# Routing and scattering the first mixture-of-experts layer of an audio tower as a software pipeline over chunks

**Profiler page.** One profiled execution on the slowest core, in us unless ns is written; L12 is line 12 of the kernel. 1 busy time (PEld: TensorE's weight loads), 2 busy tenths in 40 slices (PEclk: granted clock), 3 DMA queues, 4 the chain that ended last, 5 costly groups with the idle time before them and its releaser, 6 DMA issues. The chain is left out here.

```text
span 2317.1 us, 36812 instructions
## 1 busy us (share of the span) xinstructions
PE 1686.2 (73%) x11081; PEld 1193.5 (52%) x11081; DVE 934.8 (40%) x2528; ACT 717.3 (31%) x1791; POOL 593.0 (26%) x718
## 2 busy tenths in 40 slices
PE   3699996275797553999347756878787848987693
PEld 2355553132364343999334444677674314646683
DVE  1156663655353342222387565322453311642100
ACT  0345553023553200444102300222224324650051
POOL 0000000000010142222460037760762730211324
PEclk8789997686855655999758855999998979555596
DMA  1290000320000202777210001799994100000282
GB/s 39 92 273 1 2 2 10 113 98 1 5 2 4 59 19 57 221 226 227 84 35 1 8 21 45 245 343 303 306 369 142 44 19 1 2 1 9 101 255 77
DMA packets 252803, 223.69 MB, mean 97 GB/s; under 512 B 26179, under 2 KB 230693, under 8 KB 252568
## 3 DMA queue, kind: packets, MB, share of 16 engines
q1 hardware_dynamic: 184242, 149.49, 21.5%
q0 software_dynamic: 19712, 40.01, 5.5%
q10 hardware_dynamic: 48704, 32.38, 4.5%
HBM read 165.26 MB, written 57.44 MB: 96 GB/s over the span
## 5 line engine op out<-in xcount | busy, mean ns | idle before, releaser
L2940 POOL DMA_INDIRECT slots_in<-moe2x_xtok,moe2x_slot x144 | 149.9, 1041 | 84.1 <-issue 43.6
L3074 PE MATMUL moe2x_bank<-moe2x_xT,moe2x_w 128*128 128x128 f32 x1056 | 139.1, 287 | 40.7 <-issue 37.9
L3074 PEld LDWEIGHTS moe2x_bank<-moe2x_xT,moe2x_w 128*128 128x128 f32 x1056 | 128.1, 198 | 49.5 <-issue 36.5
L1782 PE MATMUL expert_y_ps<-expert_w,expert_hid 128*90 128x128 f32 x1024 | 122.4, 273 | 0.0
L1814 ACT ACTIVATE expert_hid<-expert_hid_ps,moe_b1T 128x180 f32<-128x180 f32 x256 | 84.0, 411 | 121.5 <-PE expert_hid_ps L1770 121.5
L1782 PEld LDWEIGHTS expert_y_ps<-expert_w,expert_hid 128*90 128x90 f32 x1024 | 113.2, 158 | 0.1
L3297 DVE COPY moe2x_xT<-moe2x_bank 128x512 f32<-128x512 f32 x66 | 45.6, 691 | 156.3 <-PE moe2x_bank L3062 156.3
L567 POOL TENSOR_TENSOR h<-h,lstm_h1T 128x64 f32<-128x64 f32 x45 | 20.9, 464 | 341.4 <-DVE lstm_h1T L543 341.4
L282 ACT ACT_TABLE_LOAD x12 | 15.4, 1283 | 289.0 <-PEq L80 289.0
L2950 POOL DMA_INDIRECT moe_got<-slots_out,moe_slot_back x72 | 77.5, 1076 | 91.0 <-DMA slots_out<-moe2x_y 69.3
L2798 POOL DMA_INDIRECT moe_got<-slots_out,moe_slot_back x72 | 77.7, 1079 | 73.8 <-SPq L60 52.2
(11 more groups left out here) (573 smaller groups left out, 3890.1 us busy)
## 6 DMA issues: line engine op xcount, KB each, us to landing
moe2x_w<-in_L_ffn_W SPq DMA_DIRECT2D x198, 192.0 KB
expert_w<-in_L_ffn_w SPq DMA_DIRECT2D x128, 256.0 KB, 3.5
slots_in<-zeros SPq DMA_DIRECT2D x1, 16896.0 KB, 61.9
moe2x_rows<-slots_in SPq DMA_DIRECT2D x66, 256.0 KB, 6.4
slots_out<-moe2x_y ACTq DMA_DIRECT2D x66, 256.0 KB
moe2x_w<-in_L_ffn_W ACTq DMA_DIRECT2D x66, 192.0 KB
sink_gates<-gate_rows SPq DMA_DIRECT2D x6, 1920.0 KB, 8.1
experts_w<-in_L_ffn_W SPq DMA_DIRECT2D x16, 514.0 KB
```

The lines of the kernel that those rows point to most:

```text
L1782: mm = pe.matmul(out, hid[p][:, f, s * HC:(s + 1) * HC], w2[g][:, f, :], start=(f == 0), stop=(f == HID - 1))
L2940: pool.indirect_dma_start(out=slots_in, out_offset=bass.IndirectOffsetOnAxis(ap=slot[:, j, t:t + 1], axis=0), in_=xtok[:, j, :], in_offset ...
L3074: mm = pe.matmul(up_ps[p][f][:, b * P:(b + 1) * P], w[r][:, b, f * P:(f + 1) * P], xT[p][:, b * P:(b + 1) * P], start=True, stop=True)
```

**Timings so far.**

- median of 3 runs: 2326.38 us (2321.43 to 2328.9)
- the profiled execution's own time: 2318.58 us
- its span in the trace: 2317.1 us
- mean granted TensorE clock: 0.77 of full speed
- busy: PE / DVE / ACT / POOL: 73% / 40% / 31% / 26%

**Computes.**

```python
x2 = layernorm(x, ln2_g, ln2_b).reshape(B * S, H)
C = CAP_FACTOR * (T * TOP_K // E)
probs = jax.nn.softmax(x2 @ wr, axis=-1)
gate_v, gate_i = jax.lax.top_k(probs, TOP_K)
gate_v = gate_v / jnp.sum(gate_v, axis=-1, keepdims=True)
ef = gate_i.reshape(-1)
gf = gate_v.reshape(-1)
oh = jax.nn.one_hot(ef, E, dtype=x2.dtype)
pos = jnp.sum((jnp.cumsum(oh, axis=0) - oh) * oh, axis=1).astype(jnp.int32)
keep = (pos < C).astype(x2.dtype)
posc = jnp.minimum(pos, C - 1)
tok = jnp.repeat(x2, TOP_K, axis=0) * keep[:, None]
buf = jnp.zeros((E, C, H), x2.dtype).at[ef, posc].add(tok)
h = jax.nn.gelu(jnp.einsum('ech,ehf->ecf', buf, w1) + b1[:, None, :])
y = jnp.einsum('ecf,efh->ech', h, w2) + b2[:, None, :]
ys = y[ef, posc] * (gf * keep)[:, None]
moe_out = ys.reshape(T, TOP_K, H).sum(axis=1).reshape(B, S, H)
```

**Modification.** The hardware loop is unrolled into Python functions. On TensorE the logits and transposes of chunk i + 1 (`route`) stand ahead of the counting matmuls of chunk i (`positions`); on VectorE the choice of chunk i + 1 (`choose`) stands ahead of the slots of chunk i (`places`). Buffers that two chunks hold at once are paired by i % 2. The experts are ranked by the logits themselves and not by their softmax; the two weights are made once for all chunks at the end, from the two best logits. The running count of a chunk, kept before as a total in PSUM added to `seen`, becomes a sum within each partition (`upto`), which a matmul with ones adds to the counts of the next chunk. The copy of the tokens out of PSUM goes from VectorE to ScalarE, the copy of the tokens ahead of their transposes is dropped, and the slots for the scatter are announced before those for the gather are written. Lines that only go away are left out here; they stand in the kernel above.

```diff
...
             yield [(wr[:], Wr), (b1n[:], B1)]
             lower = r.sb("lower", [TT, TT])
             iota_i, iota = r.sb("iota_i", [TT, E], I32), r.sb("iota", [TT, E])
...
+            lt = [r.sb(f"lt{p}", [E, LC]) for p in range(2)]
+            lg = [r.sb(f"lg{p}", [TT, QT, E]) for p in range(2)]
+            best, besti = r.sb("best", [TT, NTT, 8]), r.sb("besti", [TT, NTT, 8], U32)
+            bestf = [r.sb(f"bestf{p}", [TT, QT, TOP]) for p in range(2)]
+            oh = [r.sb(f"oh{p}", [TT, QT, TOP, E]) for p in range(2)]
+            both = [r.sb(f"both{p}", [TT, QT, E]) for p in range(2)]
+            chunk_sum, upto = r.sb("chunk_sum", [TT, E]), r.sb("upto", [TT, NLC, E])
+            pos, slot, far = (r.sb(n, [TT, QT, TOP]) for n in ("pos", "slot", "far"))
+            keep, odds = r.sb("keep", [TT, NTT, TOP]), r.sb("odds", [TT, NTT, TOP])
+            total, total_r = r.sb("total", [TT, NTT]), r.sb("total_r", [TT, NTT])
             lt_ps, lg_ps, x_ps = r.ps("lt_ps", [E, BANK]), r.ps("lg_ps", [TT, QT, E]), r.ps("x_ps", [TT, QT, P])
...
+            cum_ps, b1_ps = [r.ps(f"cum_ps{p}", [TT, BANK]) for p in range(2)], r.ps("b1_ps", [P, BANK])
+            const_ready, b1_turned = r.sem("const_ready"), r.sem("b1_turned")
+            lt_done, lt_ready, x_turned, x_ready, lg_done, lg_ready, chosen, counted, cum_done, cum_read, slots_ready = (
+                r.sem(n) for n in ("lt_done", "lt_ready", "x_turned", "x_ready", "lg_done", "lg_ready", "chosen", "counted",
+                                   "cum_done", "cum_read", "slots_ready"))
+            shifted, odds_ready = r.sem("shifted"), r.sem("odds_ready")
             stored = r.pool_dma_sem("stored")
             b2_in = r.sem("b2_in")
             block = r.block()
...
             @block.gpsimd
             def _(pool):
                 pool.memset(lower[:], 1.0)
...
                 pool.iota(iota_i[:], pattern=[[1, E]], base=0, channel_multiplier=0)
                 pool.drain()
                 pool.affine_select(out=lower[:], in_=lower[:], compare_op=ALU.is_gt, fill=0.0, base=0,
...
 
                 for j in range(NTT):
                     if j % QT == 0:
...
+                        pool.wait_ge(x_ready, j // QT + 2)
+                        pool.wait_ge(slots_ready, j // QT + 2)
                     for q in range(TOP):
                         pool.indirect_dma_start(out=slots_in, out_offset=bass.IndirectOffsetOnAxis(ap=ti[:, j, q:q + 1], axis=0),
                                                 in_=xtok[:, j, :], in_offset=None, bounds_check=SLOTS - 1,
...
             @block.tensor
             def _(pe):
                 pe.wait_ge(const_ready, 2)
...
+
+                def route(i):
+                    if i >= 1:
+                        pe.wait_ge(lt_ready, i + 1)
                     pe.matmul(lt_ps[:, 0:LC], wr[:], k.r[:, ts(i, LC)], start=True, stop=True).then_inc(lt_done, 1)
...
+                    if i >= 1:
+                        pe.wait_ge(x_ready, i + 1)
+                    for q in range(QT):
+                        mm = pe.transpose(x_ps[:, q, :], k.r[:, i * LC + q * TT:i * LC + (q + 1) * TT], k.ident[:])
+                    mm.then_inc(x_turned, 1)
                     pe.wait_ge(lt_ready, i + 2)
...
+                    if i >= 1:
+                        pe.wait_ge(lg_ready, i + 1)
                     for q in range(QT):
...
+                        mm = pe.transpose(lg_ps[:, q, :], lt[i % 2][:, q * TT:(q + 1) * TT], k.ident[0:E, 0:E])
+                    mm.then_inc(lg_done, 1)
+
+                def positions(i):
+                    p = i % 2
+                    if i >= 2:
+                        pe.wait_ge(cum_read, i)
+                    pe.wait_ge(counted, i + 2)
                     for q in range(QT):
...
+                        out = cum_ps[p][:, q * E:(q + 1) * E]
+                        last = q == QT - 1
+                        more = q + (1 if i >= 1 else 0)
+                        mm = pe.matmul(out, lower[:], both[p][:, q, :], start=(q == 0), stop=(last and more == 0), skip_group_check=True)
                         for before in range(q):
...
+                            more -= 1
+                            mm = pe.matmul(out, k.ones[0:TT, 0:TT], both[p][:, before, :], start=False, stop=(last and more == 0),
+                                           skip_group_check=True)
+                        if i >= 1:
+                            mm = pe.matmul(out, k.ones[0:TT, 0:TT], upto[:, i - 1, :], start=False, stop=last, skip_group_check=True)
                     mm.then_inc(cum_done, 1)
+
+                route(0)
+                for i in range(NLC):
+                    if i + 1 < NLC:
+                        route(i + 1)
+                    if i == 0:
+                        for f in range(HID):
+                            mm = pe.transpose(b1_ps[:, f * E:(f + 1) * E], b1n[:, f * P:(f + 1) * P], k.ident[0:E, 0:E])
+                        mm.then_inc(b1_turned, 1)
+                    positions(i)
 
             @block.scalar
             def _(act):
...
+                act.activation(odds[:, 0, 0:1], k.eps[0:TT, 0:1], ACT.Exp)
+                for i in range(NLC):
+                    act.wait_ge(lt_done, i + 2)
+                    if i >= 2:
+                        act.wait_ge(lg_done, i)
+                    act.copy(lt[i % 2][:], lt_ps[:, 0:LC]).then_inc(lt_ready, 1)
+                    act.wait_ge(x_turned, i + 2)
+                    act.copy(xtok[:, ts(i, QT), :], x_ps[:]).then_inc(x_ready, 1)
+                    act.wait_ge(lg_done, i + 2)
+                    if i >= 2:
+                        act.wait_ge(chosen, i)
+                    act.copy(lg[i % 2][:], lg_ps[:]).then_inc(lg_ready, 1)
                 act.wait_ge(b1_turned, 2)
                 act.copy(b1T[:], b1_ps[:, 0:HID * E].rearrange("p (f e) -> p f e", e=E))
...
+                act.wait_ge(shifted, 2)
+                act.activation(odds[:], odds[:], ACT.Exp).then_inc(odds_ready, 1)
 
             @block.vector
             def _(dve):
                 dve.wait_ge(const_ready, 2)
...
+
+                def choose(i):
+                    p = i % 2
+                    dve.wait_ge(lg_ready, i + 2)
+                    for q in range(QT):
+                        dve.max(best[:, QT * i + q, :], lg[p][:, q, :])
                     dve.drain()
                     for q in range(QT):
...
+                        dve.max_index(besti[:, QT * i + q, :], best[:, QT * i + q, :], lg[p][:, q, :])
+                    dve.drain().then_inc(chosen, 1)
+                    dve.tensor_copy(bestf[p][:], besti[:, ts(i, QT), 0:TOP])
                     dve.drain()
+                    dve.tensor_tensor(oh[p][:].rearrange("p q t e -> p (q t) e"), iota[:].unsqueeze(1).to_broadcast([TT, QT * TOP, E]),
+                                      bestf[p][:].rearrange("p q t -> p (q t)").unsqueeze(2).to_broadcast([TT, QT * TOP, E]), ALU.is_equal)
+                    dve.drain()
+                    if i >= 2:
+                        dve.wait_ge(cum_done, i)
+                    dve.tensor_tensor(both[p][:], oh[p][:, :, 0, :], oh[p][:, :, 1, :], ALU.add)
+                    dve.drain()
+                    by_tile = both[p][:].rearrange("p q e -> p e q")
+                    if i == 0:
+                        dve.tensor_reduce(upto[:, 0, :], by_tile, AX_X, ALU.add)
+                    else:
+                        dve.tensor_reduce(chunk_sum[:], by_tile, AX_X, ALU.add)
+                        dve.drain()
+                        dve.tensor_tensor(upto[:, i, :], upto[:, i - 1, :], chunk_sum[:], ALU.add)
+                    dve.drain().then_inc(counted, 1)
+
+                def places(i):
+                    p = i % 2
+                    dve.wait_ge(cum_done, i + 2)
                     for q in range(QT):
...
+                        dve.tensor_tensor(oh[p][:, q, :, :], cum_ps[p][:, q * E:(q + 1) * E].unsqueeze(1).to_broadcast([TT, TOP, E]),
+                                          oh[p][:, q, :, :], ALU.mult)
+                    dve.drain().then_inc(cum_read, 1)
+                    dve.tensor_reduce(pos[:], oh[p][:], AX_X, ALU.add)
                     dve.drain()
...
+                    kept = keep[:, ts(i, QT), :]
+                    dve.tensor_scalar(kept, pos[:], float(CAP), None, ALU.is_lt)
                     dve.tensor_scalar(pos[:], pos[:], float(CAP - 1), None, ALU.min)
                     dve.drain()
...
+                    dve.tensor_scalar(far[:], kept, -float(NOWHERE), float(NOWHERE), ALU.mult, ALU.add)
+                    dve.scalar_tensor_tensor(out=slot[:], in0=bestf[p][:], scalar=float(CAP), in1=pos[:], op0=ALU.mult, op1=ALU.add)
                     dve.drain()
...
+                    dve.tensor_tensor(ti[:, ts(i, QT), :], slot[:], far[:], ALU.add)
+                    dve.drain().then_inc(slots_ready, 1)
+                    dve.tensor_copy(tg[:, ts(i, QT), :], slot[:])
```

(92 more changed lines are left out.)

**Estimate beforehand.** GpSimd's scatter chain was taken as the bound: 48 scatters at 1.3 us end at about 850 instead of 906.5, 56 us sooner, less 4 us for late slots: 2326 - 52 = 2274 us, 8 times in 10 between 2264 and 2288.

**After the run.** New time over old: 0.9751, so faster.

The kernel takes 2267.97 us (median of 4 runs, 2261.75 to 2271.69) against 2325.39 us before (4 runs, 2321.43 to 2328.9): a ratio of 0.9751, with a 95% interval from 0.9721 to 0.9781, or 57 us less. The profiled execution took 2271.12 us with a span of 2269.6 us.

What follows compares the result with a forecast made beforehand.

Steps and rivals of the forecast that it cites:

- The limit: Routing block: GpSimd's eight scatters a chunk, 10.4 us at a 1.3 us pitch, become the limit or nearly so.
- The first scatter: Start of GpSimd's scatters: at about 788 us instead of 795.3, about 7 us earlier.
- The deduction of 4 us for late slots: GpSimd's scatter chain: 4 us taken off the 56 us gain for chunks whose slots come late.
- the forecast's own sum: Work per chunk in the routing block: TensorE near 10 us at half clock, VectorE about 7, GpSimd's scatters 10.4.
- the 52 us of the forecast: Whole kernel: last scatter ends 56 us sooner, less 4 us for late slots, so 2326 - 52 = 2274 us.
- The way to end slower: GpSimd's scatters: denser VectorE and unrolled code stretch each from 1.3 to 2.65 us, kernel 2335 us; slower given 0.02.

**Why the prediction was right, and where its sum was off.**

**The main cause.** The expert block opens 8.0 us behind the start of the last of 48 indirect scatters, before and after. Before, choice, counting and slots of a chunk ran one behind the other for 20.3 us, and GpSimd, with 10.4 us of scatters a chunk, sat idle for 50.3 us between chunks. After, slots come every 7.3 us and GpSimd never waits for them once it has begun; the block shrank from 143.6 to 87.2 us, and the kernel from 2325.4 to 2268.0, where 2274 had been forecast, between 2264 and 2288. With half of the scatters left out the block fell by 24.1 us more and GpSimd waited for slots again, so the scatters are the limit that was reached.

**The limit was named rightly.** The forecast said that GpSimd's 10.4 us a chunk would become the limit. From the first scatter to the last, 784.12 to 846.49 us, lie 47 pitches of 1.327 us on average; at the 1.30 us that was assumed they would take 61.1 us, and they took 62.4. Five scatters of 1.15 to 1.34 us, in place of 0.99 to 1.00 like the others, make up this difference. The two weights, made for all chunks at the end, were done by 821.4 us, so that they hid behind the scatters as forecast.

**The first scatter was mis-sized, and its reason held only in part.** It was forecast about 7 us earlier, counted from the block's start, because the softmax is gone while the second chunk's choice now stands ahead of the first slots; it came 25.4 - 16.9 = 8.5 us earlier. The softmax is the smaller part of that. With look-ahead and softmax both undone the first scatter still came 5.8 us earlier than before, and 3.2 of these are the counting of the first chunk, which took 7.50 us before (783.33 to 790.83) and 4.30 there (781.23 to 785.53); with the look-ahead alone undone, and the softmax gone, it came 2.7 us earlier again. The second chunk's choice cost nothing: with the look-ahead undone the first scatter came 16.9 us behind the start too, because VectorE then stood idle for 4.38 us until the first counts were there, while in the changed kernel it fills this time with the second choice (776.22 to 780.42 us). With the softmax put back into the choices the look-ahead does cost here: the first scatter came 5.3 us later, since two of the longer choices stand ahead of it.

**The deduction of 4 us for late slots was wrong.** No slots were late. By the forecast's own sum none had to be: it gave TensorE near 10 us a chunk at its lower clock level and VectorE about 7, both less than the scatters' 10.4, and no row stood behind the 4 us. Measured, TensorE needed 9.2 us a chunk at the lower level (its logits start at 792.24 and again at 801.48 us), and less before, when it had the full level from about 772 to 789 us (a chunk's logits took 1.86 us at 768.28 and 1.02 at 778.42). VectorE needed 7.3 us in the first full chunk (its choice starts at 783.36 and again at 790.63 us). The longest step from one chunk's slots to the next was 8.3 us (804.96 to 813.26). So the slots ran ahead of the scatters from the start, and the 52 us of the forecast became 56.4 in the block: the 4 us and over 1 us at the first scatter came on top, and the longer scatters took 1 us off. The median's 57 us agrees with that within its interval.

**The way to end slower came to 1 us.** The fear was that a denser VectorE would hold up the scatters, to 2.65 us each. Between 784 and 789 us VectorE was busy for 4.31 of 5 us, and the median scatter of the block took 994 ns against 993 before. The Trainium skill, "SBUF — State Buffer", section "SBUF: two separate sides", warns that GpSimd can be kept from writing its DMA descriptors while VectorE runs an instruction that takes the port pair which the two share. This trace agrees with it on a small scale: four scatters, of 1.34, 1.15, 1.33 and 1.16 us, each start 0.14 to 0.24 us after VectorE has begun a TENSOR_TENSOR with two inputs in SBUF (the scatter at 785.66 us behind `route_oh` at 785.42), and cost 1.0 us together. The kernel before has one such scatter, 1.12 us at 803.38 behind a TENSOR_TENSOR at 803.20. The fear was not empty: in the third layer's block of the same execution, where such an instruction takes 1.76 us, three of 144 scatters took 2.05, 2.05 and 2.39 us, at a median of 0.99:

```profile
1340.39 1.76 DVE L3233 TENSOR_TENSOR moe2x_oh<-moe2x_iota,moe2x_bestf 120x1536 f32<-120x1536 f32 x1
...
1340.62 2.39 POOL L2978 DMA_INDIRECT slots_in<-moe2x_xtok,moe2x_slot  x1 [0.30 <-issue]
```

All eight end 0.86 to 0.89 us after the VectorE instruction does (here 1343.01 against 1342.15), so what a scatter loses grows with the instruction beside it; in the changed block such an instruction is at most 0.69 us long. No run changed these instructions by themselves. The first scatter of the block, 1.24 us before and after, is another matter: before, it ran from 795.30 to 796.54 us with VectorE idle up to 796.27, so it was no sign of this danger.

**Which part of the change paid for what.** Undone alone, the look-ahead (choice and counting of a chunk again behind the slots of the one before) gives back 17.3 us of the block's 56.4, and the softmax put back into each chunk 5.7; both give back 32.9, more than the sum of 23.0. The medians, 2286.1, 2271.4 and 2297.6 us, are too coarse to show it. That is what a floor does: without the look-ahead the chunk is 14.1 us long and only what lies over the scatters' 10.4 us shows; with the softmax alone it is about 10 us and only the lead-in ahead of the first scatter shows; with both it is 16.9 us, and the softmax shows in every chunk. The remaining 23.5 us (143.6 to 120.1) belong to the rest: the shorter counting, the token transposes that no longer wait for the chunk before, the moved copies and the slots announced sooner. That was read from the trace before and the one with both undone, and not run by itself. In a middle chunk the counting went from 7.50 us (803.68 to 811.18) to 5.87 (829.78 to 835.65), as 14 matmuls take the place of 18. From the counts to the next chunk's first work on its logits it went from 6.05 (790.83 to 796.88) to 3.85 us (835.65 to 839.50), and the choice grew from 6.80 to 7.14 us by the sum in each partition. That is 3.5 us a chunk, 17.5 over five, and with the 5.8 us of the earlier first scatter 23.3. How it splits among the single edits stays open.

**What to carry to other kernels.**

Where a block ends with a serial chain on one engine, find that chain's own pitch first (here eight scatters of 1.30 us): it tells how short the work ahead of it has to become, and that anything shorter buys only the lead-in ahead of the first link. Two cures for the same wait overlap under such a floor, so price each by undoing it alone and both together, and read the length of the block in the trace where the whole kernel's time scatters by more than the difference. The next gain in this block is fewer scatters, as the run with half of them shows, or scatters that start sooner, which was not tried, and not a faster choice.

**What the runs showed that was not expected.**

What is left of the differences between the six profiled executions, once the length of `route1` is taken off, lies in one later block whose code none of these kernels changes: the experts of the third layer. Its matmuls from the first to the last start (count, min/median/max ns, first and last start), before, after, and with both parts undone:

```profile
L3074 PE MATMUL moe2x_bank<-moe2x_xT,moe2x_w x1056: 274/275/582, 1473.4 to 1755.8; 128*128 128x128 f32 x176
```

```profile
L3112 PE MATMUL moe2x_bank<-moe2x_xT,moe2x_w x1056: 274/275/553, 1415.5 to 1707.4; 128*128 128x128 f32 x176
```

```profile
L3120 PE MATMUL moe2x_bank<-moe2x_xT,moe2x_w x1056: 275/275/434, 1448.3 to 1743.0; 128*128 128x128 f32 x176
```

That is 282.4, 291.9 and 294.7 us for the same work. The three other experiments had 286.1, 291.0 and 281.9. Take this stretch and `route1` off the span, and 1891.1, 1890.5 and 1891.3 us are left, 1889.7 to 1892.8 over all six profiles. Each kernel has only one profile, so that this block also makes the 7 to 16 us by which runs of one and the same kernel differ is likely, but not shown. The DMA engines are busy all through that stretch, before and after:

```profile
1473.40:1756.20 282.80, 229.16 (x1842) 217.57 (x1843) 109.22 (x204) 76.38 (x130) 141.34 (x136) 0.96 1.02 328
```

```profile
1415.50:1707.80 292.30, 232.50 (x1842) 219.85 (x1843) 109.78 (x204) 76.22 (x130) 141.65 (x137) 0.95 1.01 319
```

The last two columns are the DMA share and GB/s: 328 in the shorter and 319 in the longer. That the transfers set the pace there is read from the busy DMA engines, and what makes them faster in one execution than in another was not tried. The longer block explains why the two profiled executions lie only 47 us apart while the blocks lie 56.4 us apart.

With half the scatters the end of the block also came 1.7 us sooner behind the last scatter (827.25 to 833.56 us, 6.3 us, against 8.0 from 846.49 to 854.48). Why was not tried.
